# z of groups 1 to 15 as seven half-size block products, with x turned a group ahead

## The diff under test

In groups 1 to 15, z is no longer four banks of twelve 512-column matmuls. m and x turned are cut into 2 x 2 blocks of 256 x 256, and z comes from seven block products (Strassen's method in Winograd's form), each twelve 256-column matmuls. The four sums of m's blocks are made once, in the first group, which keeps the old z. The four sums of x's blocks are made on GpSimd from `halfT` a group ahead, split into parts by ScalarE (high) and GpSimd (low). Products 1, 6, 7 and 4 add up in bank 0; ScalarE copies the bank out after each of the first three, VectorE adds products 2, 5 and 3 to these copies, and the sums are split, two of the low parts on GpSimd. VectorE turns x of the next group at the front of each step and moves the rest of the softmax behind it; in group 1 that comes after the first step's softmax. `y` is gone: residual and norm are made in `x_sb`, whose loads come earlier; normalising comes after v's first copy. The loads and turns of the start are in another order.

```diff
-        m_split = sb("m_split", [P, C, 2, D], F32R)
+        m_split = sb("m_split", [P, 8, H, 2, W], F32R)
         xT = sb("xT", [P, 2, C, 2, ROWS], F32R)
         zT = sb("zT", [P, C, 2, ROWS], F32R)
+        t_raw = sb("t_raw", [P, 4, H, W])
+        t_split = sb("t_split", [P, 4, H, 2, W], F32R)
+        parts = sb("parts", [P, 6, D])
...
+        Z_ORDER = (2, 1, 5, 6, 7, 4, 3)
+        A11, A21, A12, A22 = range(4)
+        LEFT = {1: A11, 2: A12, 4: A22, 5: 4, 6: 5, 7: 6, 3: 7}
+        RIGHT_SUM = {5: 0, 6: 1, 7: 2, 4: 3}
+        Z_BANK = {1: 0, 6: 0, 7: 0, 4: 0, 2: 1, 5: 2, 3: 2}
+        V_BANK = (1, 0, 2, 3)
...
+            load_turned(0)
...
+            sp.wait_ge(w_low, H)
+            sp.wait_ge(w_low_pool, C - H)
+            load_rows(1)
+            sp.wait_ge(wq_turned, C)
+            load_rows(0)
+            load_turned(1)
+            load_turned(2)
+            for g in range(G - 1):
+                if g + 3 < G - 1:
+                    load_turned(g + 3)
+                store(g)
+                if g + 2 < G:
+                    load_rows(g + 2)
...
-            def z_chunk(slot, i):
-                split_product(product[i][:], lambda c, s: m_split[:, c, s, i * P:(i + 1) * P],
-                              lambda c, s: xT[:, slot, c, s, :]).then_inc(z_ready, 1)
-            def v_tile(slot, r):
-                split_product(product[r][:], lambda c, s: xT[:, slot, c, s, r * P:(r + 1) * P],
+            def right(k, slot, kk, t):
+                if k in RIGHT_SUM:
+                    return t_split[:, RIGHT_SUM[k], kk, t, :]
+                c = kk if k == 1 else H + kk
+                n = 1 if k == 3 else 0
+                return xT[:, slot, c, t, n * W:(n + 1) * W]
+            def z_product(g, slot, k):
+                if k in RIGHT_SUM:
+                    pe.wait_ge(t_low, 4 * (g - 1) + RIGHT_SUM[k] + 1)
+                for j in range(H):
+                    mm = split_product(product[Z_BANK[k]][:, j * W:(j + 1) * W],
+                                       lambda c, s: m_split[:, LEFT[k], c, s, j * P:(j + 1) * P],
+                                       lambda c, s: right(k, slot, c, s), chunks=range(H), starts=k in (1, 2, 5) and j == 0,
+                                       last=H - 1, goes_on=True)
+                mm.then_inc(z_done, 1)
...
+                pe.wait_ge(first_z_low, 1)
+                v_tile(0, 0, FIRST_V_BANK)
+                logits_of(0, 0, first=True)
+                pe.wait_ge(v_low, R)
+                pe.wait_ge(m_sums_low, H)
             def step(g, half, slot, first=False, last=False):
-                if not first:
-                    pe.wait_ge(turned_low, halves_before(g) + 2)
-                for i in range(C):
-                    if not first:
-                        pe.wait_ge(v_low, R * g - R + i + 1)
-                    elif i > 0:
-                        pe.wait_ge(v_low, i)
-                    if first and i == 0:
-                        for c in range(C):
-                            pe.wait_ge(m_low, c + 1)
-                            mm = split_product(product[0][:], lambda c, s: m_split[:, c, s, 0:P],
-                                               lambda c, s: xT[:, 0, c, s, :], chunks=[c])
-                        mm.then_inc(z_ready, 1)
-                    else:
-                        z_chunk(slot, i)
-                    if not first and i in (1, 2):
-                        attend(g - 1, 2 * i - 2)
-                        attend(g - 1, 2 * i - 1)
+                if first:
+                    first_step()
+                    return
+                pe.wait_ge(turned_low, halves_before(g) + 2)
+                pe.wait_ge(v_low, R * g - R + 1)
+                z_product(g, slot, 2)
+                pe.wait_ge(v_low, R * g - R + 2)
+                z_product(g, slot, 1)
+                pe.wait_ge(v_low, R * g - R + 3)
+                z_product(g, slot, 5)
+                pe.wait_ge(z_kept, 3 * (g - 1) + 1)
+                z_product(g, slot, 6)
+                for r in (0, 1):
+                    attend(g - 1, r)
+                pe.wait_ge(z_kept, 3 * (g - 1) + 2)
+                z_product(g, slot, 7)
+                for r in (2, 3):
+                    attend(g - 1, r)
+                pe.wait_ge(z_kept, 3 * (g - 1) + 3)
+                z_product(g, slot, 4)
+                pe.wait_ge(z_added, 3 * (g - 1) + 2)
+                z_product(g, slot, 3)
...
+                pe.wait_ge(z_added, 3 * (g - 1) + 1)
+                v_tile(slot, 0)
+                logits_of(g, slot)
...
+            def keep(g, i, k):
+                act.wait_ge(z_done, z_place(k, g))
+                nc.scalar.copy(parts[:, i], product[0][:]).then_inc(z_kept, 1)
+            def added_part(g, i, J, n):
+                act.wait_ge(z_added, 3 * (g - 1) + i + 1)
+                nc.scalar.copy(z_block(HIGH, J, n), two_rows(parts[:, 3 + i])).then_inc(z_high, 1)
+            def z21_part(g):
+                act.wait_ge(z_done, z_place(4, g))
+                nc.scalar.copy(z_block(HIGH, 1, 0), two_rows(product[0][:])).then_inc(z_high, 1)
...
             def step(g, half, slot, first=False, last=False):
-                if not first:
+                def turn_part(h):
+                    turn_high(halves_before(g + 1) + h, h, h, xT[:, 1 - slot])
+                def t_parts(tiles):
+                    for i in tiles:
+                        t_part(g + 1, i)
+                if first:
+                    turn_part(0)
+                    first_z_part(0)
+                    m_sums_part(0)
+                    turn_part(1)
+                    first_z_part(1)
+                    first_z_part(2)
+                    first_z_part(3)
+                    m_sums_part(1)
+                    t_parts((0, 1))
+                    v_part(g, FIRST_TILES[3], 3)
+                    t_parts((2, 3))
+                else:
                     act.wait_ge(logits_ready, g)
                     act.wait_ge(v_ready, R * g)
-                for i in range(C):
-                    z_part(g, i)
-                    if not last and i in (1, 2):
-                        turn_high(halves_before(g + 1) + i - 1, i - 1, i - 1, xT[:, 1 - slot])
-                if not first:
-                    normalise(g - 1, 1 - slot)
+                    if not last:
+                        turn_part(0)
+                        turn_part(1)
+                    keep(g, 0, 1)
+                    added_part(g, 0, 0, 0)
+                    keep(g, 1, 6)
+                    keep(g, 2, 7)
+                    added_part(g, 1, 1, 1)
+                    z21_part(g)
+                    if not last:
+                        t_parts((0, 1))
+                    added_part(g, 2, 0, 1)
+                    if not last:
+                        t_parts((2, 3))
                     act.wait_ge(out_ready, R * g)
                     v_part(g, 0)
+                    normalise(g - 1, 1 - slot)
                     if not last:
                         v_part(g, 1)
-                else:
-                    v_part(g, FIRST_TILES[3], 3)
...
+            def add_up(g, i, k, kept):
+                dve.wait_ge(z_done, z_place(k, g))
+                dve.wait_ge(z_kept, 3 * (g - 1) + kept + 1)
+                nc.vector.tensor_tensor(parts[:, 3 + i], product[Z_BANK[k]][:], parts[:, kept],
+                                        ALU.add).then_inc(z_added, 1)
+            def z21_part(g):
+                dve.wait_ge(z_high, C * (g - 1) + 3)
+                nc.vector.tensor_tensor(z_block(LOW, 1, 0), two_rows(product[0][:]), z_block(HIGH, 1, 0).bitcast(F32),
+                                        ALU.subtract).then_inc(z_low, 1)
...
+            def turn_half(g, h, first=False):
+                dve.wait_ge(x_quads_loaded, 16 * C * (g + 1))
                 if first:
-                    v_part(g, FIRST_TILES[3], 3)
+                    dve.wait_ge(tile_low, R)
                 else:
-                    v_part(g, 0)
+                    dve.wait_ge(t_added, 4 * g)
+                turn(halves_before(g + 1) + h, h, x_quads[:], first)
+            def rest(g):
                 fold_and_mask(g)
                 subtract_max(g)
-                if not first:
-                    v_part(g, 1)
-                softmax(g, first)
-                if not first:
-                    v_part(g, 2)
+                v_part(g, 1)
+                softmax(g, False)
                 blocks_part(g)
-                if not first:
-                    v_part(g, 3)
-            steps(dve, step)
-            dve.wait_ge(stored[1], 16 * (G // 2))
+                v_part(g, 2)
+                make_mask(g + 1)
+                v_part(g, 3)
+            def first_step():
+                turn_half(0, 0, True)
+                add_m(0)
+                first_z_part(0)
+                turn_half(0, 1, True)
+                first_z_part(1)
+                m_sums_part(0)
+                add_m(1)
```

(156 more changed lines are left out.)

179 lines of the change are left out of this document (89 added, 90 removed).

## The program it belongs to

```python
# feature is x (128, 64, 512); graph is adj (128, 64, 64); weight, wq, wk are (512, 512); all float32 but adj
output = jnp.einsum('bni,io->bno', feature, weight)
q = jnp.einsum('bni,io->bno', feature, wq)
k = jnp.einsum('bni,io->bno', feature, wk)
alpha = jnp.einsum('bno,bmo->bnm', q, k)
alpha = jnp.maximum(alpha, 0.0) * (graph != 0).astype(alpha.dtype)
alpha = jax.nn.softmax(alpha, axis=1)
attended = jnp.einsum('bnm,bmo->bno', alpha, output)
result = _layernorm(x + attended, axis=-1)
```

## The kernel as it stood

| what | us |
|---|---|
| median of the runs | 484.98 |
| the profiled execution's own time | 484.91 |
| its span in the trace | 482.9 |
| TensorE busy (matmuls) | 472.2, 98% of the span |
| VectorE busy | 300.9, 62% |
| ScalarE busy | 182.1, 38% |
| GpSimd busy | 104.6, 22% |
| mean of one ScalarE copy of a bank of z, 128 x 512 (L424) | 0.589 |
| mean of one VectorE low part of z, 128 x 512 (L551) | 0.681 |
| mean of one GpSimd low part of x turned, 128 x 1024 (L775) | 2.405 |
| mask of a group on VectorE (L606, L609) | 0.26 and 0.45 |

### Profiler output for the unedited kernel

The page is one execution under the profiler, slowest core; times in us unless marked ns, Lnnn a source line. Parts: engine busy times, 40 slices in busy tenths (PEclk is TensorE's granted clock), DMA queues, the critical chain, the costliest instruction groups (busy, mean ns, idle before and its releaser), DMA issues.

```text
span 482.9 us, 6645 instructions
## 1 busy us (share of the span) xinstructions
PE 472.2 (98%) x2335; PEld 399.3 (83%) x2335; DVE 300.9 (62%) x572; ACT 182.1 (38%) x291; POOL 104.6 (22%) x116
## 2 busy tenths in 40 slices
PE   7999999999999999999999999999999999999994
PEld 5888788888888888888888888888888888888884
DVE  4665856657565665756567575656757565675656
ACT  4433343333433334343433434343343434334142
POOL 1103230503113050311305031130503113050013
PEclk9999999999999999999999999999999999999998
DMA  9997119081451808145190814609082450905022
GB/s 208 229 182 189 64 50 213 0 221 41 124 137 50 211 0 192 69 125 135 38 222 0 204 57 116 145 37 223 0 185 76 118 143 25 235 0 174 0 89 87
DMA packets 70873, 55.70 MB, mean 115 GB/s; under 512 B 18640, under 2 KB 53456, under 8 KB 70864
## 3 DMA queue, kind: packets, MB, share of 16 engines
q1 hardware_dynamic: 70416, 55.19, 45.6%
q10 hardware_dynamic: 448, 0.39, 0.3%
HBM read 38.80 MB, written 16.78 MB: 115 GB/s over the span
## 4 chain that ended last, share of the span: by engine, by line
PE 94%; DVE 2%; DMA 1%; ACT 1%; SPq 1%; issue 1%; POOL 0%; POOLq 0%; DVEq 0%; ACTq 0%
PE product L250 70%; PE raw_logits L269 9%; PE attended L303 9%; PE raw_logits L271 3%; PE raw_logits L250 1%; PE attended L250 1%; DMA x_quads<-in_x 1%; SPq L159 0%; DVE zT L529 0%; PE attended L288 0%; SPq L163 0%; DVE blocks L647 0%; DVE logits L616 0%; DVE halfT L517 0%; DVE zT L551 0%
## 5 line engine op out<-in xcount | busy, mean ns | idle before, releaser
L250 PE MATMUL product<-w_split,xT 128*128 128x512 f32 (+1 forms) x780 | 182.1, 388 | 1.7 <-DVE xT L524 1.4
L250 PE MATMUL product<-xT,m_split 128*128 128x512 f32 x768 | 181.7, 389 | 0.0
L250 PEld LDWEIGHTS product<-w_split,xT 128*128 128x128 f32 x780 | 143.7, 188 | 31.7 <-DVE xT L524 1.8
L250 PEld LDWEIGHTS product<-xT,m_split 128*128 128x128 f32 x768 | 144.1, 188 | 29.9
L775 POOL TENSOR_TENSOR xT<-halfT,xT 128x1024 fp32r<-128x1024 f32 x30 | 72.1, 2405 | 301.4 <-ACT xT L400 301.4
L551 DVE TENSOR_TENSOR v<-product,v 128x512 fp32r<-128x512 f32 x63 | 43.4, 689 | 89.6 <-ACT v L428 89.1
L424 ACT CAST zT<-product 128x512 fp32r<-128x512 f32 x64 | 37.6, 589 | 134.2 <-PE product L250 134.1
L551 DVE TENSOR_TENSOR zT<-product,zT 128x512 fp32r<-128x512 f32 x64 | 43.6, 681 | 59.0 <-ACT zT L424 58.9
L435 ACT ACTIVATE y<-y,shift,rstd 128x512 f32<-128x512 f32 x63 | 46.5, 805 | 47.1 <-POOL shift L793 47.1
L428 ACT CAST v<-product 128x512 fp32r<-128x512 f32 x63 | 36.7, 584 | 67.3 <-PE product L250 67.3
L269 PE MATMUL raw_logits<-xT,zT 128*128 128x256 f32 x256 | 60.1, 332 | 0.1
(11 more groups left out here) (64 smaller groups left out, 183.0 us busy)
## 6 DMA issues: line engine op xcount, KB each, us to landing
x_sb<-in_x SPq DMA_DIRECT2D x16, 1024.0 KB, 8.7
x_quads<-in_x SPq DMA_DIRECT2D x60, 256.0 KB, 6.3
out<-y SPq DMA_DIRECT2D x15, 1024.0 KB, 5.4
adj_sb<-in_adj SPq DMA_DIRECT2D x8, 256.0 KB, 4.4
y<-in_L_gnn_wk SPq DMA_DIRECT2D x16, 64.0 KB, 4.2
y<-in_L_gnn_wq SPq DMA_DIRECT2D x2, 512.0 KB, 5.1
out<-y SPq DMA_DIRECT2D x4, 256.0 KB, 2.0
x_sb<-in_L_gnn_weight SPq DMA_DIRECT2D x6, 128.0 KB, 4.4
```

Source lines behind the costliest of these rows:

```text
L250: mm = nc.tensor.matmul(bank, stationary(c, s), moving(c, t), start=(c == 0 and s == t), stop=(c == C - 1 and s == LOW))
```

## Measured

About level: a run takes 0.27% more time than it did.

| | kernel before | changed kernel |
|---|---|---|
| median of the runs, us | 484.81 (16 runs, 484.53 to 485.38) | 486.05 (16 runs, 15 of them 484.98 to 487.11) |
| the profiled execution's own time | 484.91 | 485.24 |
| its span in the trace | 482.9 | 483.5 |
| TensorE, VectorE, ScalarE, GpSimd busy | 472.2, 300.9, 182.1, 104.6 | 462.9, 345.2, 244.1, 300.7 |
| granted TensorE clock over the execution | 0.997 | 0.989 |

The ratio of the changed kernel to the kernel before is 1.0027, 95% interval 1.0018 to 1.0036: slower by 0.27%, or 1.2 us. One further execution of the changed kernel, of 658.73 us at a granted clock of 0.654, was disturbed and is left out of the ratio; it is in the median of 486.05, and without it the median is 485.91.

The account below looks back on a forecast made before the run. The prediction took TensorE to bound every steady group. From 484.98 us it took 13.1 for 15 groups and added 6.6 for group 1, 1.7 for the last group and 0.8 for the start: 481.0 us, range 476 to 485.5.

Parts of the forecast that it names:

- The wait in group 1: Before the fourth product of group 1, TensorE idles 6.6 us until ScalarE's first copy of bank 0.
- The step that failed: In the sum, group 1 costs 6.6 us of TensorE idling, with no term for slower matmuls afterwards.
- The win of a group: In each of 15 groups, z falls from 10.88 to 10.01 us on TensorE: 0.87 us less, 13.1 in all.
- the arithmetic's 1.36: In each group, the arithmetic alone would promise an eighth of z, 1.36 us.
- The start: At the kernel's start, reordered loads and turning may cost 0.8 us.
- The last group: Normalising four tiles (3.0 us) stands between v's first copy and the exponential; blocks come about 1.7 us late.
- The strongest way to slower: In 15 groups, the copy, sum and split chain stalls TensorE 0.5 us each, 7.5 us, giving about 488.5 us.

## Review

### Why the prediction failed

The forecast was 481.0 us, faster than the kernel before; the kernel took 486.05, slower by 0.27%. **The main cause of the outcome:** the 15 groups with the new products win 11.1 us (27.50 instead of 28.24 us each), and the hand-over from group 0 to group 1 gives 9.2 of it back. There TensorE waits 7.2 us (the kernel before waited 0.46 at that place) for one ScalarE copy of a bank, which stands behind VectorE's softmax of group 0, a mask, two turns of x and two high parts; and the granted clock falls to half (1.2 of 2.4 GHz) in that idle time, so the next matmuls cost 2.0 us more. With ScalarE's first two copies of that group put ahead and nothing else changed, the kernel took 481.88 us. With the wait left in place and filled with matmuls that nobody reads, it took 483.52, and the clock stayed at full. The first group's later end (2.1 us) and the last group's late blocks (1.2) turn the rest of the win into a loss.

Point by point:

- **The wait in group 1 was forecast at 6.6 us and measured 7.2.** Its chain and its place were right. One part was not: the softmax of group 0 was taken at 5.8 us, as in the kernel before, and took 6.8, since masking and subtraction of the maximum took 0.90 and 0.95 us instead of 0.42 each beside GpSimd; the rest of the chain was 0.3 us shorter than forecast.
- **The step that failed: the idle time was priced as idle time alone.** The sum had 6.6 us for TensorE's idle time in group 1 and nothing for the matmuls behind it, which it took at full clock. The trace shows the granted clock at 0.50 from 60 to 66 us, 2.93 us instead of 1.43 for the fourth product, and 2.0 us in all (1.7 when the wait was filled and the same pieces compared). The kernel before had no such hole: its longest wait of TensorE after the first two microseconds was 1.4 us.
- **The win of a group was forecast at 0.87 us and measured 0.74**, 2.0 us over 15 groups. The seven products run at 0.119 to 0.122 us a matmul, not all at 0.119, and the attended rows between them take 1.39 us where they took 1.36. That the win is far under the arithmetic's 1.36 was right: from 256 to 512 columns a matmul goes from 0.120 to 0.227 us, so 256 columns cost 0.107 and about 0.013 us stay in each of these matmuls when the width is halved, and there are now 36 more of them in a group. GpSimd's block sums have no part in it: with them cut to 4 of 256 columns the group still took 27.50 us.
- **The start was forecast at 0.8 us and measured 2.1.** VectorE has eight half-width sums and two low parts of 1024 columns more in the first group, which the forecast took for free. The loads and turns that the 0.8 was meant for cost only 0.3 (the first z matmul of group 0 starts at 31.48 us instead of 31.20). The new operations also ran long, with both inputs in SBUF while GpSimd made low parts and block sums: 2.43 us for the first of the low parts and 1.23 for the second, 1.06 and 1.51 us for two sums that took 0.41 and 0.42 the first time. TensorE waited 1.6 us for z before the logits. With VectorE's order changed so that this wait went, the wait in group 1 grew to 8.3 us and the kernel took 485.91, as long as before: TensorE's wait before the logits cost nothing of its own. Two chains end close together at the copy in group 1, VectorE's and that of GpSimd's block sums for group 1, and the forecast took VectorE's times as if GpSimd were not working beside it. How much of the 2.1 us and of the wait these sums make is not measured: no run moved or cut them in the first group.
- **The last group was forecast at 1.7 us late, and was right in kind:** TensorE waited 1.2 us for the blocks (0.85 us in the ledger of the two traces), and the kernel took 484.83 us, 1.2 less, when the four tiles were normalised ahead of v's first copy there.
- **The strongest way to slower was named wrongly.** It was to be 0.5 us a group, over all groups; TensorE has no wait at all in the steady groups, and the loss is in the first, second and last group.

With these sizes (the 0.5 is the wait for the blocks that the kernel before had in group 1) the forecast's own sum gives 484.98 - 11.1 + 7.2 - 0.5 + 2.0 + 2.1 + 0.9 = 485.6 us, between the profiled execution's 485.24 and the median's 486.05. The forecast left about 4 us between itself and no change, and the four errors (rounded: 2.0 for the clock, 2.0 for the win, 1.3 for the start, 0.6 for the wait) were all to the same side; only the last group came out 0.5 to 0.8 us cheaper than forecast.

### What to carry to other kernels

A rewrite of a steady loop is also a rewrite of its first pass: look for the engine that works without a pause through the prologue and for what runs beside it, and let no copy that releases a busy engine's bank stand behind its work in program order. Price a forecast hole of TensorE of several microseconds twice, once as idle time and once as the matmuls behind it at half clock, and look for a cheap reordering before giving the hole away: here two moved copies turned a loss of 1.2 us into a win of 2.9. Halving a matmul's width does not halve its time; take the ratio from two widths in the trace before counting on saved arithmetic.

### What the runs showed of the hardware

**VectorE slows down beside GpSimd only in some operations.** In the steady groups of the changed kernel VectorE's low part of the z block that lies in SBUF takes 1.39 us, while the same-sized one out of PSUM takes 0.69; the masking, also with both inputs in SBUF, takes 1.25 us. With GpSimd's block sums cut to a few columns (VectorE, 100 to 155 us):

```profile
L744 DVE TENSOR_TENSOR zT<-product,zT 128x512 fp32r<-128x512 f32 x2 | 1.4, 691 | 0.7 <-ACT zT L546 0.7
L749 DVE TENSOR_TENSOR zT<-parts,zT 128x512 fp32r<-128x512 f32 x2 | 1.4, 691 | 0.1
```

and in the changed kernel itself, the same view:

```profile
L749 DVE TENSOR_TENSOR zT<-parts,zT 128x512 fp32r<-128x512 f32 x2 | 2.8, 1391 | 0.1
L810 DVE SCALAR_TENSOR_TENSOR logits<-logits,mask 128x256 f32<-128x256 f32 x2 | 2.5, 1252 | 0.1
```

In order of time the masking starts at 108.25 and ends at 109.51, while GpSimd's two low parts started at 106.69 and ended at 109.23. It ends 0.3 us after they do, and takes 0.43 in the kernel before, so it looks held up until about then and not slowed throughout. The Trainium skill, in "SBUF — State Buffer", "SBUF: two separate sides", says that a VectorE operation with two SBUF inputs and a GpSimd operation that reads SBUF share one pair of ports as an exclusive lock, where the loser fully blocks. The trace agrees, with the figures above, and the operations with an input in PSUM stay at 0.69 us beside the same GpSimd work. In the first group, with VectorE's order changed there, the masking took 1.57 us and ended 0.3 us after the GpSimd sum that had started with it.

**The clock fell behind a short wait too, in some executions.** The changed kernel's executions spread over 2.1 us (484.98 to 487.11), with granted clocks of 0.989 down to 0.982. Traces of two of the edited kernels (that with only the last group's normalising moved and that with the small sums) show a second fall, in the logits of group 0, behind the 1.6 us wait for z; here the one with small sums, the columns as above:

```profile
49.00:50.00 1.00, 1.00 (x6) 1.00 (x6) 0.97 (x3) 0.00 (x0) 1.00 (x2) 0.50 0.00 0
50.00:51.00 1.00, 1.00 (x7) 1.00 (x7) 0.29 (x1) 0.00 (x0) 1.00 (x2) 0.50 0.00 0
51.00:52.00 1.00, 1.00 (x6) 1.00 (x6) 0.00 (x0) 0.36 (x1) 1.00 (x2) 0.50 0.07 16
```

The changed kernel's own profiled execution has a clock of 1.00 there and its next z matmul at 50.58 us; in this trace it starts at 52.16, 1.6 us later. That fits the spread, and why filling the wait in group 1 did not narrow it, but neither is shown. Four traces with the same 1.6 us wait have a clock of 1.00 there, so the wait alone does not bring the fall; and with VectorE's order changed, where that wait is gone from the trace, the kernel still spreads from 484.90 to 486.44. What decides which executions have the second fall was not tried.
